# First two attention stacks filled by SBUF to SBUF transfers, with the head order of Q and K permuted

### What is the reference?

```python
# x: (2, 1024, 128), 16 heads of 8, latent 32, all float32
q = (x @ Wq + bq).reshape(B, S, H, Dh)
latent = x @ Wl + bl
k = (latent @ Wk + bk).reshape(B, S, H, Dh)
v = (latent @ Wv + bv).reshape(B, S, H, Dh)
scores = einsum('bihd,bjhd->bhij', q, k) * Dh ** -0.5
attn = softmax(scores)
out = einsum('bhij,bjhd->bihd', attn, v).reshape(B, S, D) @ Wo + bo
x = layernorm(x + out)
x = layernorm(x + ffn(x))   # router with 6 statistics, top 2 of 32 experts with capacity 80, 16 group adapters
```

### What does the change do?

The columns of Wq and Wk, and the elements of bq and bk, are put in another order inside each pair of heads (two copies on VectorE for the weights), so that 16 neighbouring partitions hold the 8 rows of a head pair interleaved. Each of the 8-row blocks of a stack, [8, 2, S], can then be written from 16 partitions of the split Q or K by one transfer within SBUF. The first two stacks are filled so, with 16 transfers of 64 KB for Q and 16 for K, and their bound rows by four transfers on ScalarE's queue; only then are the parts of sequence 0 stored to DRAM. VectorE's split of sequence 1, which overwrites the source, also waits for these transfers. Later stacks are still read from DRAM, from a layout with head pairs next to each other. The counts of keep_warm matmuls are changed, the bias loads go to ScalarE's queue, and the rows of zeros that end each qst block are set by GpSimd.

```diff
-WARM = 8, 18, 8, 10, 14, 14, 26, 20, 3, 20, 14
+WARM = 8, 8, 8, 10, 14, 14, 26, 20, 3, 2, 10, 4
...
-        kparts_d = dram("kparts_d", [B * H, 3 * DH, S], F32)
-        qparts_d = dram("qparts_d", [B * H, NSPLIT * DH, S], F32)
-        shift_d = dram("shift_d", [B * H, NSPLIT, S], F32)
+        kparts_d = dram("kparts_d", [B * H // 2, 3 * DH, 2, S], F32)
+        qparts_d = dram("qparts_d", [B * H // 2, NSPLIT * DH, 2, S], F32)
+        shift_d = dram("shift_d", [B * H // 2, NSPLIT, 2, S], F32)
...
+            def first_products(which, u):
+
+                stack, f = ((qst, q_f), (kst, k_f))[which]
+                for half in range(2):
+                    rows = slice(QUAD * u + 2 * DH * half, QUAD * u + 2 * DH * (half + 1))
+                    for slot in range(2 * NSPLIT):
+                        src = high[which] if slot in ((0, 2), (0, 3))[which] else f[0]
+                        first = HALF_P * half + slot * DH
+                        sp.dma_start(stack[u][first:first + DH, :, :], src[rows, :]).then_inc(stacks_in[u], 16)
...
+            sp.wait_ge(s["q_parts_ready"], 2)
+            for u in range(2):
+                first_products(0, u)
+            sp.wait_ge(s["k_parts_ready"], 2)
+            for u in range(2):
+                first_products(1, u)
             store_parts(0)
-            sp.wait_ge(s["stack_set"], 4)
-            sp.wait_ge(s["q_stored"], 16 * 2)
-            sp.wait_ge(s["k_stored"], 16 * 3)
-            load_products(0, 0, stacks_in[0])
             sp.wait_ge(s["flag_ready"], 1)
...
-            load_shift(0, 0)
-            load_products(0, 1, stacks_in[1])
-            load_shift(0, 1)
...
-                    pe.wait_ge(s["wqkv_in"], 16 * 4)
+                    pe.wait_ge(s["w_permuted"], 2)
...
+            keep_warm(WARM[11], 5)
             pe.wait_ge(s["consts_in"], 16)
...
-                    pe.wait_ge(stacks_in[u], 160 * it + 160)
+                    pe.wait_ge(stacks_in[u], 160 * it + 288)
...
-                        k = c * HPG + hd
+                        k = c * HPG + 2 * (hd % 2) + hd // 2
...
+            act.wait_ge(s["stack_set"], 8)
+            for u in range(2):
+                for half in range(2):
+                    row, head = HALF_P * half + PROD, HPG * u + 2 * half
+                    act.dma_start(qst[u][row:row + 1, :, :], bound[head:head + 2, :]).then_inc(stacks_in[u], 16)
...
+            dve.wait_ge(s["wqk_in"], 32)
+            for w, permuted in ((wq_s, wq_p), (wk_s, wk_p)):
+                dve.tensor_copy(permuted[:, :].rearrange("k (g d m) -> k g d m", g=2 * HGS, m=2),
+                                w[:, :].rearrange("k (g m d) -> k g d m", g=2 * HGS, m=2)).then_inc(s["w_permuted"], 1)
...
+            for u in range(2):
+                dve.wait_ge(stacks_in[u], 288)
             dve.wait_ge(s["q_stored"], 16 * 2)
             dve.wait_ge(s["k_stored"], 16 * 3)
...
+                    pool.memset(qst[u][first:first + NSPLIT, :, :], 0.0).then_inc(s["stack_set"], 1)
```

More of the change, by code:

```diff
@@ L73, in constants @@
     c[:, C_IO:C_IO + P] = np.arange(P)[None, :]
-    c[:, C_HEAD:C_HEAD + QUAD] = np.arange(P)[:, None] // DH == np.arange(QUAD)
+    row, head = np.arange(P)[:, None], np.arange(QUAD)
+    c[:, C_HEAD:C_HEAD + QUAD] = (row // (2 * DH) == head // 2) & (row % 2 == head % 2)
     c[:, C_SLOT:C_SLOT + 2 * HGS] = np.arange(P)[:, None] % 32 // DH == np.arange(2 * HGS) % HGS
@@ L152, in build @@
             xT_s = sb("xT_s", [P, T], F32, region)
+            wq_p, wk_p = sb("wq_p", [P, D], F32, region), sb("wk_p", [LAT, D], F32, region)
             lat_s = [sb(f"lat_s{b}", [LAT + 1, S], F32, region) for b in range(B)]
@@ L157, in build @@
         probs = sb("probs", [P, ERING, GU, QH], F32, attention)
+        part = sb("part", [P, 2, QH], F32, attention)
         assert nc.sbuf_base >= project_end
         den = sb("den", [P, 2, QH], F32, attention)
-        part = sb("part", [P, 2, QH], F32, attention)
         attention.close()
@@ L193, in build @@
         PS = ctx.enter_context(nc.psum_tensor("PS", [P, 8, 512], F32))
-        names = ("consts_in x_in latent_in xT_in wqkv_in bias_in wo_in router_in lat_one "
+        names = ("consts_in x_in latent_in xT_in wqk_in wv_in bias_in wo_in router_in lat_one "
                  "q_ps lat_ps k_ps v_ps lat_ready k_f_ready k_mean v_ready q_f_ready "
@@ L199, in build @@
                  "q_sq_ready k_sq_ready heads_ready lengths_ps bound_step bound_ready gate_ready gate_ps flag_ready bound_stored "
-                 "stack_set vst_set pool_hot "
-                 "pre_loaded pre_scores pre_max pre_T pre_split pre_stored pre_step "
+                 "w_permuted stack_set vst_set pool_hot "
+                 "pre_reloaded pre_loaded pre_scores pre_max pre_T pre_split pre_stored pre_step "
                  "scores_ready exp_done av_done den_step norm_done v_staged "
@@ L222, in _ @@
             sp.dma_start(xT_s[:, 0:S], xT[:, 0:S]).then_inc(s["latent_in"], 16)
-            sp.dma_start(wq_s[:, :], Wq).then_inc(s["wqkv_in"], 16)
+            sp.dma_start(wq_s[:, :], Wq).then_inc(s["wqk_in"], 16)
             sp.dma_start(xT_s[:, S:T], xT[:, S:T]).then_inc(s["xT_in"], 16)
[L225 to L230, removed]
+            sp.dma_start(wk_s[:, :], Wk).then_inc(s["wqk_in"], 16)
+            sp.dma_start(wv_s[0:LAT, :], Wv).then_inc(s["wv_in"], 16)
+            sp.dma_start(wv_s[LAT:LAT + 1, :], bv.rearrange("(a n) -> a n", a=1)).then_inc(s["wv_in"], 16)
             sp.dma_start(cst[:, :], consts).then_inc(s["consts_in"], 16)
             sp.wait_ge(s["zero_set"], 1)
-            sp.dma_start(shift_d[:, 1:NSPLIT, :], zero[0:2 * B * H, :, :].rearrange("p n d -> p (n d)")
+            sp.dma_start(shift_d[:, 1, :, :], zero[0:2 * B * H, :, :].rearrange("p n d -> p (n d)")
                          ).then_inc(s["zero_stored"], 16)
@@ L241, in store_parts @@
                     sp.wait_ge(s["q_parts_ready"], NSPLIT * b + part_no + 1)
-                    sp.dma_start(qparts_d[b * H:(b + 1) * H, part_no * DH:(part_no + 1) * DH, :], part[0]
+                    sp.dma_start(qparts_d[b * 2 * HGS:(b + 1) * 2 * HGS, part_no * DH:(part_no + 1) * DH, :, :], part[0]
                                  ).then_inc(s["q_stored"], 16)
@@ L245, in store_parts, with of_heads @@
                     for slot in range(part_no, 3, NSPLIT):
-                        sp.dma_start(kparts_d[b * H:(b + 1) * H, slot * DH:(slot + 1) * DH, :], part[1]
+                        sp.dma_start(kparts_d[b * 2 * HGS:(b + 1) * 2 * HGS, slot * DH:(slot + 1) * DH, :, :], part[1]
                                      ).then_inc(s["k_stored"], 16)
-            def of_heads(rows_d, group, odd):
-                by_group = rows_d.rearrange("(g m a) r t -> g a r m t", m=HPG // 2, a=2)
-                return by_group[bass.ds(group, 1), odd].rearrange("g r m t -> (g r) m t")
+            def of_heads(rows_d, it, u, half):
+                return rows_d[bass.ds((it * 2 + u) * 2 + half, 1)].rearrange("g r m t -> (g r) m t")
             def load_products(it, u, done):
-                for odd in range(2):
-                    kg, qg = of_heads(kparts_d, it * 2 + u, odd), of_heads(qparts_d, it * 2 + u, odd)
+                for half in range(2):
+                    kg, qg = of_heads(kparts_d, it, u, half), of_heads(qparts_d, it, u, half)
                     for rep in range(NSPLIT):
-                        first = HALF_P * odd + rep * NSPLIT * DH
+                        first = HALF_P * half + rep * NSPLIT * DH
                         rows = slice(first, first + NSPLIT * DH)
@@ L262, in load_products, with load_shift @@
                         sp.dma_start(qst[u][rows, :, :], qg).then_inc(done, 16)
[L264 to L268, removed]
-            def row_maxima():
[L272 to L279, removed]
-                sp.wait_ge(s["pre_stored"], 16 * B * H)
+            def load_shift(it, u, done):
+                for half in range(2):
+                    first = HALF_P * half + PROD
+                    sp.dma_start(qst[u][first:first + NSPLIT, :, :], of_heads(shift_d, it, u, half)).then_inc(done, 16)
@@ new lines, in row_maxima @@
+            def row_maxima():
+                with sp.Fori(0, B * H // 2) as r:
+                    for pair in range(2):
+                        for rep in range(NSPLIT):
+                            rows = slice(rep * NSPLIT * DH, (rep + 1) * NSPLIT * DH)
+                            sp.dma_start(kst[1][rows, 0, :],
+                                         kparts_d[r, rep * DH:(rep + NSPLIT) * DH, pair, :]).then_inc(s["pre_loaded"], 16)
+                            sp.dma_start(qst[1][rows, 0, :], qparts_d[r, :, pair, :]).then_inc(s["pre_loaded"], 16)
+                        sp.wait_ge(s["pre_split"], 2 * r + pair + 1)
+                        sp.dma_start(shift_d[r, :, pair, :].rearrange("c (n i) -> n c i", i=P), shp[:, :, :]
+                                     ).then_inc(s["pre_stored"], 16)
```

(85 more changed lines are left out.)

### Where does the old version spend its time?

The page is one execution under the profiler, slowest core; times in us unless marked ns, Lnnn a source line. Parts: engine busy times, 40 slices in busy tenths (PEclk is TensorE's granted clock), DMA queues, the critical chain, the costliest instruction groups (busy, mean ns, idle before and its releaser), DMA issues.

```text
span 478.1 us, 7030 instructions
## 1 busy us (share of the span) xinstructions
PE 403.6 (84%) x2502; PEld 183.6 (38%) x2502; DVE 213.5 (45%) x437; ACT 296.5 (62%) x313; POOL 100.0 (21%) x101
## 2 busy tenths in 40 slices
PE   8983999999999999999999999988058899979500
PEld 2631322222222322223252232443024699879500
DVE  4750041244313442144438879588988112112163
ACT  3621799999999999999969989552000022213126
POOL 6000030000000000000000121021500767777602
PEclk9776999999999999999999999995579779989955
DMA  4289779956000660007601000000000148820063
GB/s 133 59 215 121 239 216 377 369 69 91 0 0 8 83 89 1 0 0 91 88 3 45 1 1 23 1 22 1 1 0 1 28 132 290 255 67 16 18 176 88
DMA packets 24005, 40.85 MB, mean 85 GB/s; under 512 B 4144, under 2 KB 16888, under 8 KB 23984
## 3 DMA queue, kind: packets, MB, share of 16 engines
q1 hardware_dynamic: 21872, 38.73, 32.8%
q0 software_dynamic: 2048, 1.72, 1.5%
q10 hardware_dynamic: 64, 0.13, 0.1%
HBM read 30.47 MB, written 11.01 MB: 87 GB/s over the span
## 4 chain that ended last, share of the span: by engine, by line
PE 61%; issue 11%; ACT 9%; DMA 7%; DVE 6%; SPq 2%; POOL 2%; ACTq 0%; POOLq 0%; DVEq 0%
PE PS L460 21%; PE PS L439 20%; ACT probs L713 7%; PE PS L622 5%; PE PS L644 2%; DMA xrow<-x_d,gidx 2%; PE PS L492 2%; DMA qst<-shift_d 2%; PE PS L627 2%; DMA kparts_d<-k_f 1%; PE PS L645 1%; PE PS L365 1%; PE PS L532 1%; POOL routed_d L1276 1%; PE PS L538 1%
## 5 line engine op out<-in xcount | busy, mean ns | idle before, releaser
L713 ACT ACTIVATE probs<-PS 128x1536 f32<-128x1536 f32 (+1 forms) x176 | 236.8, 1415 | 32.0 <-PE PS L439 29.9
L460 PE MATMUL PS<-probs,vst 128*32 128x512 f32 x1024 | 136.3, 605 | 0.2 <-ACT probs L713 0.2
L439 PE MATMUL PS<-qst,kst 34*128 34x512 f32 x512 | 122.4, 465 | 11.6 <-DMA qst<-shift_d 8.2
L439 PEld LDWEIGHTS PS<-qst,kst 34*128 34x128 f32 x512 | 50.2, 185 | 131.1 <-ACT probs L713 102.9
L911 DVE LOAD_MASK_SELECT den<-PS x16 | 0.2, 14 | 141.6 <-PE PS L460 141.6
L776 ACT ACTIVATE sil<-PS 128x320 f32<-128x320 f32 (+1 forms) x32 | 11.8, 370 | 75.3 <-PE PS L622 71.8
L913 DVE RECIPROCAL den<-den 128x512 f32<-128x512 f32 x16 | 53.6, 3353 | 0.6
L365 PE MATMUL PS<-zero 128*128 128x512 bf16 x155 | 44.0, 448 | 1.4 <-DVE zero L802 1.4
L1217 POOL COPY vst<-v_s 128x256 f32<-128x256 f32 x8 | 3.2, 399 | 176.6 <-PE PS L460 135.1
L1270 POOL DMA_INDIRECT xrow<-x_d,gidx x32 | 31.0, 970 | 38.5 <-issue 37.6
L460 PEld LDWEIGHTS PS<-probs,vst 128*32 128x32 f32 x1024 | 20.1, 108 | 47.4 <-issue 46.0
(11 more groups left out here) (197 smaller groups left out, 356.1 us busy)
## 6 DMA issues: line engine op xcount, KB each, us to landing
ring<-in_wgroups SPq DMA_DIRECT2D x16, 960.0 KB, 7.4
kst<-kparts_d SPq DMA_DIRECT2D x32, 128.0 KB
qst<-qparts_d SPq DMA_DIRECT2D x32, 128.0 KB
kparts_d<-k_high SPq DMA_DIRECT2D x4, 512.0 KB, 8.6
routed_d<-zero SPq DMA_DIRECT2D x8, 256.0 KB, 3.6
rt<-routed_d SPq DMA_DIRECT2D x8, 256.0 KB, 4.5
xT_s<-in_xT SPq DMA_DIRECT2D x2, 512.0 KB, 4.9
qparts_d<-q_high SPq DMA_DIRECT2D x2, 512.0 KB, 8.2
```

The costliest lines, as they stand in the source:

```text
L439: mm = pe.matmul(PS[:, 3 * (g % 2) + k % GU, :], kst[u][rows, pair, c * P:(c + 1) * P].bitcast(F32R), qst[u][rows, pair, ih * QH:(ih + 1) ...
L460: mm = pe.matmul(PS[32 * hd:32 * hd + 32, 6 + u, :], vst[u][:, c, hd, :], probs[:, of % ERING, k % GU, :], start=(c == 0), stop=(c == BT - 1),
L713: act.activation(probs[:, g % ERING, 0:n, :], PS[:, 3 * (g % 2):3 * (g % 2) + n, :], ACT.Exp, scale=SCALE).then_inc(s["exp_done"], 1)
```

### How fast was the old version?

| what | value |
|---|---|
| median of 3 runs | 479.68 us (478.71 to 480.03) |
| profiled execution, its own time | 479.92 us |
| its span in the profile | 478.1 us |
| mean granted TensorE clock | 0.909 |
| busy share, TensorE / ScalarE / VectorE / GpSimd | 84% / 62% / 45% / 21% |
| first score matmul | 44.22 us |
| expert weights issued (8 transfers of 960 KB) | 72.08 to 77.06 us |

### What was predicted before the run?

Transfers were taken to bound the kernel up to the first scores, then a chain of TensorE and ScalarE in the attention loop. 479.7 - 10 (round trip) - 1.2 (warming) + 2 (stall) = 470.5 us, 80% range 466.5 to 476.

### Faster or slower?

Change in run time: +22.2%.

The kernel became slower: 586.12 us (583.68 to 588.90, 4 runs) against 479.86 us beside it, ratio 1.2215 with a 95% interval of 1.2137 to 1.2292. The profiled execution has a span of 582.2 us instead of 478.1, and a mean granted TensorE clock of 0.720 instead of 0.909.

A forecast was written before the change was run, and what follows sets the result against it.

The forecast's parts named there:

- the 2 us for the stall of the second iteration: Second iteration's first stack, queued behind the weights: needed near 97 us, landing at 97 to 101 us; 2 us given back.
- the one on the stores of sequence 1: Before the loop: sequence 0's stores come behind the fills, so sequence 1 is split and stored about when it was.
- The round trip through DRAM is off the path, worth 10 us: Before the first scores: K filled within SBUF at 120 GB/s, first score near 34 us instead of 44.2; 10 us.
- fewer warming matmuls 1.2 us more: Between first scores and loop: 10 instead of 14 matmuls on zeros, 0.36 us each; 1 to 1.5 us, counted as 1.2.
- an earlier loop is worth its full length: Attention loop: what follows depends on its end, so an earlier start counts in full unless a later transfer is late.
- The rival that I named: Fills: 16 to 8 partitions within SBUF at 60 GB/s, 2 MB from 13 to 47 us, 482 us; slower overall 0.06.

### Why was the prediction wrong?

The forecast was 470.5 us with a range of 466.5 to 476, and slower by over 0.3% had a chance of 6%. The kernel took 586.12 us. The term that failed is the 2 us for the stall of the second iteration: it measured 21.4 us of standing and 87.9 us of low clock behind it. Two steps led to it, the one on the stores of sequence 1 and the one that priced a stall at its length; the second is by far the larger.

**The main cause.** The second iteration's first stack (the stacked rows of Q and K) landed behind the expert weights, 21.4 us after TensorE needed it. In that gap TensorE's clock fell from 2.4 to 1.2 GHz, and the matmuls of the attention loop did not raise it again: an iteration took 101 us instead of 61. Of the 104.1 us between the two traces, 21.4 are the gap and 87.9 the clock, against 8.7 gained; 3.5 come later. With the weights and the stores of zeros moved behind all stacks there was no gap, and the changed kernel took 474.59 us.

The gap has two sources. The stores of sequence 0 stand behind the fills of the first stacks. And the new DRAM layout of the split Q and K has 8 head pairs outermost where there were 16 heads: a store to 8 blocks ran at half the DMA rate (share 0.51 and 209 GB/s, against 1.03 and 420). Together they put the issue of the expert weights off by 14 us. Cutting each store of the old kernel into two of 8 blocks gave 591.13 us in one execution. But with the stores over 16 blocks again the changed kernel still stood for 9.1 us, lost the clock, and took 568.14 and 569.47 us in the two executions that agree. As far as these two runs show, either source alone was enough.

**The round trip through DRAM is off the path, worth 10 us, and fewer warming matmuls 1.2 us more.** The mechanism was right, the size was not quite reached. The first score moved from 44.22 to 37.09 us, not to 34, since the fills are dearer to issue (0.71 us from one to the next, not 0.46) and ran at a DMA share of about 0.5 and 75 to 83 GB/s, not 120. From the first score to the third exponential, from which ScalarE runs on, it was 5.7 us instead of 7.3. That exponential came 8.7 us earlier; with the transfers of weights moved behind the stacks it was 10.1 us, kept to the end of the loop. That an earlier loop is worth its full length was not borne out by the times: they were 474.59 us against 478.14 for the old kernel with the same move, 3.6 us, and what becomes of the rest behind the loop stayed open. The rival that I named, transfers within SBUF at half the rate, was partly true: at 75 to 83 GB/s and with the dearer issues the first score came 3 us later than forecast.

The Trainium skill, page "DMA: Bandwidth & Descriptors", section "Why a DMA increments its semaphore by 16 and not by 1", says that a transfer is spread over the largest number of engines, up to 16, that divides the slowest dimension of both sides. The traces agree three times: 16 partitions into [8, 2, S] and 128 partitions into [8, 8, 2, S] both show a share near 0.5, and 128 into [16, 8, S] near 1.0.

**"Sequence 1 is split and stored about when it was."** This step failed, and with it the forecast of when the stack would land. It was reckoned with the rate of the stores before the change. Sequence 1 was split at 55.1 us instead of 31.75, and the load of x, which stands in the queue between its stores and the weights, was issued at 73.37 instead of 59.34. With the stores over 16 blocks again, x was issued at 63.12 us and the gap was 9.1 us: about 10 of the 14 us are the stores' outer count, the rest their place behind the fills. The next stack was not asked for near 82 us either, but at 91.84, since its issues stand behind those of the weights on the same queue. I read the diff's change of layout as one for the loads only.

**"I count 2 us of stall."** This is the step that cost most. That the stack is queued behind the weights and lands late was right; the size was not, 21.4 us. And the price of a stall was taken to be its length, with nothing for the clock: that was 87.9 us. I had a row that hints at it: in the 8 us without work ahead of the first score the clock of the old kernel had a mean of 0.71 (it was at 0.50 from 40 us on), and it came back to 1.00 near 50 us, after a few microseconds of matmuls on zeros. With 20 matmuls on zeros once behind the gap the changed kernel took 500.35 us, the gap still in it: what is left is then 20.5 us over the old kernel. In the old kernel with its stores cut in two a gap of 5.5 us was enough to bring the following iterations to 101 us each, as after the gap of 21.4. Whether a stall of 2 us, as forecast, would have kept the clock no run shows.

The Trainium skill, page "TensorE: Matmul & The Clock Gate", section "HAM oscillation — how this bites in real kernels", describes a TensorE that waits for a transfer and goes on at half the clock. The trace agrees for the fall. The section "What's actually happening" of that page has the low clock as the default which activity releases; here the loop's TensorE is busy for 101 of 101 us by the profile and the clock stays at 0.50. So for these matmuls the measurement decides: being busy by that count did not release it.

**The smaller warming counts.** Not at fault: from 44 to 99 us the changed kernel ran at clock 1.00, and with the weights out of the way it kept that to the end of the loop.

### What carries over to other kernels?

A change of a DRAM layout changes every transfer that touches it: look at the outermost count of both sides of each one, and at the DMA share while it runs alone, before reusing the old rate. When an early stage is shortened, list what later stages have queued on the same path and how much slack each had, because the demand moves forward and the queue may not. Here the slack was about 5 us, an estimate: in the old kernel the DMA engines were quiet again from some 103 us, and the stack was needed at 108.2. And a loop that keeps TensorE's clock up is not one that brings it back: price a gap in it as the gap plus the clock for the rest of the loop, and try a few warming matmuls behind a wait that may come late: here 20 of them, once, won 85.8 us back.

### What did the runs show of the hardware that was not expected?

- The loop's matmuls (34 rows, or 32 columns, of 128) hold a clock of 1.00 for 190 us and more once it is there, but did not raise it from 0.50 in 221 us with TensorE busy all the time. It came back when the projection began, 128x128 matmuls in float32 from 339.5 us on: 0.86 in 340 to 345 us, then 1.00. 6.26 us of 128x512 matmuls on zeros did it too.
- A wait of 5.5 us was enough to lose the clock for the iterations that followed: 1.00 ahead of it, 0.50 from 120 us on, and still 0.50 from 200 to 301 us.
- While stores of 512 KB from 128 partitions ran alone, the DMA engines moved 420 GB/s into 16 blocks and 209 GB/s into 8, each block of contiguous rows in both cases.
- An issue on SyncE's queue took 0.67 us for 16 partitions into [8, 2, S] within SBUF, against 0.42 us for the loads of before into the same stack.
